# LayerNorm of token blocks 2 and 3 moved into the x1 stage, the order of early loads changed, and the first square split

**Profile.** How to read it: one execution, slowest core, us unless ns; L and a number is a source line. 1 busy time by engine, 2 the same in 40 slices (tenths; PEclk the granted TensorE clock), 3 DMA queues, 4 the chain that set the end, 5 groups by cost and what they waited for, 6 DMA issues and landing times.

```text
span 865.8 us, 12100 instructions
## 1 busy us (share of the span) xinstructions
PE 841.6 (97%) x3938; PEld 392.4 (45%) x3938; DVE 460.4 (53%) x582; ACT 384.0 (44%) x455; POOL 238.6 (28%) x175
## 2 busy tenths in 40 slices
PE   4899999999999999999999999999999999999998
PEld 4434544444444444444444444444444444444443
DVE  5997756877777575577777158762121122122112
ACT  8977855777777000477777201123203302311320
POOL 2474713222222000222222224433303302311320
PEclk9999999999999999999999999999999999999999
DMA  9983022244432632122220526760120001001001
GB/s 311 353 219 109 1 73 56 78 97 109 97 101 79 157 105 85 38 73 73 73 73 11 209 56 142 146 154 0 26 89 7 1 36 36 0 12 61 0 0 48
DMA packets 57020, 73.54 MB, mean 85 GB/s; under 512 B 38144, under 2 KB 40064, under 8 KB 55328
## 3 DMA queue, kind: packets, MB, share of 16 engines
q1 hardware_dynamic: 56992, 73.18, 30.4%
HBM read 59.81 MB, written 4.96 MB: 75 GB/s over the span
## 4 chain that ended last, share of the span: by engine, by line
PE 91%; DMA 3%; DVE 3%; SPq 1%; ACT 1%; issue 1%; POOL 0%; POOLq 0%; DVEq 0%; ACTq 0%
PE bank L1311 22%; PE bank L1106 18%; PE bank L1107 18%; PE bank L1105 18%; PE lora_bank L1327 10%; DMA lora_split<-hidden_region 1%; DMA hidden_region<-in_wmod 1%; PE bank L1099 1%; PE lora_bank L1175 1%; DMA z_region<-in_codes_a 1%; DVE x_region L718 1%; DMA weights_region<-gates 0%; PE bank L1166 0%; SPq L263 0%; DVE scratch_region L852 0%
## 5 line engine op out<-in xcount | busy, mean ns | idle before, releaser
L465 POOL TENSOR_TENSOR hidden_region<-scratch_region,hidden_region 128x512 f32 x112 | 147.1, 1314 | 502.0 <-ACT hidden_region L582 502.0
L969 DVE SCALAR_TENSOR_TENSOR scratch_region<-bank,scratch_region 128x512 f32<-128x512 f32 x112 | 77.3, 690 | 234.8 <-PE bank L1311 146.1
L1311 PE MATMUL bank<-x_region,dequant_region 128*128 (+1 forms) x896 | 194.0, 379 | 0.0
L538 ACT ACTIVATE dequant_region<-dequant_region 128x1536 f32<-128x1536 f32 (+1 forms) x118 | 177.5, 1544 | 5.3 <-DVE dequant_region L724 3.2
L1105 PE MATMUL bank<-x_region,weights_region 128*128 128x512 f16 x448 | 169.8, 379 | 0.0
L1106 PE MATMUL bank<-x_region,weights_region 128*128 128x512 f16 x448 | 169.8, 379 | 0.0
L1107 PE MATMUL bank<-x_region,weights_region 128*128 128x512 f16 x448 | 169.8, 379 | 0.0
L582 ACT ACTIVATE hidden_region<-scratch_region 128x512 f32 (+1 forms) x112 | 70.4, 629 | 195.8 <-DVE scratch_region L969 195.8
L1311 PEld LDWEIGHTS bank<-x_region,dequant_region 128*128 x896 | 87.6, 98 | 105.8 <-issue 0.3
L1327 PE MATMUL lora_bank<-down_weights_region,hidden_region 128*128 128x512 f16 x448 | 97.5, 379 | 1.0 <-DVE weights_region L1061 1.0
L1105 PE MATMUL bank<-down_weights_region,hidden_region 128*128 128x512 f16 x224 | 84.9, 379 | 0.0
(11 more groups left out here) (132 smaller groups left out, 765.1 us busy)
## 6 DMA issues: line engine op xcount, KB each, us to landing
dequant_region<-in_scales_m SPq DMA_DIRECT2D x28, 384.0 KB, 5.4
z_region<-in_codes_m SPq DMA_DIRECT2D x9, 768.0 KB, 6.7
z_region<-in_codes_a SPq DMA_DIRECT2D x4, 1024.0 KB, 11.4
z_region<-in_x SPq DMA_DIRECT2D x8, 512.0 KB, 3.9
weights_region<-in_x SPq DMA_DIRECT2D x16, 256.0 KB, 2.6
dequant_region<-gates SPq DMA_DIRECT2D x16, 256.0 KB, 6.4
weights_region<-gates SPq DMA_DIRECT2D x16, 256.0 KB, 3.9
out<-weights_region SPq DMA_DIRECT2D x16, 256.0 KB, 2.0
```

Of the source, the lines that this page charges most:

```text
L465: pool.tensor_tensor(dst[:, 1], hidden_row[:, s], dst[:, 0], ALU.subtract).then_inc(hid_lo, 1)
L538: act.activation(dst, dst, ACT.Square, bias=bias, scale=scale).then_inc(sq_ready, 1)
L969: dve.scalar_tensor_tensor(hidden_row[:, s], up_bank[s], scale, hidden_row[:, s], ALU.mult, ALU.mult)\
L1311: last = pe.matmul(bk.rearrange("p (t n) -> p t n", t=4), F_gu[:, 2 * i + s, g, k * P:(k + 1) * P], h2T[:, bass.ds(4 * tg, 4), a, k], star ...
```

**Starting point.**

- median of 3 executions: 870.3 us (867.99 to 870.44)
- the profiled execution: time, span: 867.9 us, 865.8 us
- TensorE matmul busy: 841.6 us, 97%
- VectorE, ScalarE, GpSimd busy: 460.4, 384.0, 238.6 us
- granted TensorE clock, whole span: 1.0

**Computes.**

```python
mod = (silu(c) @ wmod).reshape(8, 6, 1, -1)
sa, ca, ga, sb, cb, gb = (mod[:, i] for i in range(6))
h = layernorm(x) * (1 + ca) + sa
# block 1: W = NF4[codes] * scales, each linear has W and a LoRA pair A, B
q, k, v = lin(h, 0), lin(h, 1), lin(h, 2)
x1 = h + lin((q + k + v) / 3, 3)
d = lin(silu(lin(x1, 4)) * lin(x1, 5), 6)
x = x + ga * (x1 + d)
# block 2: layernorm with sb, cb, gated feed-forward with plain weights, gate gb
```

**Patch.** Seven things are done at once. Lines left out are renamings and moves of the same kind.

1. The codes of unit 0 are loaded and clipped in two halves, and the first square is done in two halves. `lora_hi` moves from ScalarE (after its first square) to VectorE (after the three clips of unit 0).
2. x blocks 0 and 1 and modulation weight 2 are loaded ahead of the LoRA rows; TensorE multiplies weight 2 (`mod_wide(2)`) ahead of `prep_attn(0)`.
3. VectorE does `ln_first(1)` after `attn_low(3)` and no longer modulates block 1; ScalarE modulates block 1 after its last square.
4. The transposes of blocks 2 and 3 follow x1's first and second tile on TensorE; ScalarE modulates block 2 after `x1_high(0, 0)`, VectorE block 3 after `x1_low(0, 1)`.
5. `attn_high(2)` follows square 5 of unit 3 and not square 4.
6. GpSimd's order of low parts, powers and normalisations changes.
7. The squares and products of the first MLP tile, and `ln_first(2)` and `ln_first(3)`, are placed anew among the x1 tiles.

```diff
@@ sync
-            load_codes_a(0)
+            sp.dma_start(codesA[:, 0, 0:2 * H], codes_a[0, :, 0:2 * H]).then_inc(codes_head, 16)
+            sp.dma_start(codesA[:, 0, 2 * H:NU], codes_a[0, :, 2 * H:NU]).then_inc(codesA_in[0], 16)
...
             load_codes_a(2)
+            load_x(0)
+            load_x(1)
+            load_wmod(2)
             sp.wait_ge(lora_out, 64)
...
-            load_x(0)
-            load_x(1)
-            for n in range(2, 4):
-                load_wmod(n)
+            load_wmod(3)
             load_codes_a(3)
@@ gpsimd
             ln_low(0, 0, hT)
+            ln_low(1, 1, hT)
             ln_power(1, 4)
             ln_normalise(1, 0)
             ln_normalise(1, 1)
-            ln_low(1, 1, hT)
             ln_low(2, 2, hT)
             ln_power(2, 4)
+            ln_normalise(2, 0)
             ln_low(3, 3, hT)
-            ln_normalise(2, 0)
             ln_normalise(2, 1)
+            ln_low(4, 4, hT)
             ln_power(3, 4)
             ln_normalise(3, 0)
-            ln_low(4, 4, hT)
             ln_low(5, 5, hT)
@@ scalar
+            def square_first():
+                f, scale, bias, _again = SQUARES[0]
+                dst = sq_a(f, 0)
+                act.wait_ge(clip_head, 1)
+                act.activation(dst[:, 0:2 * H], dst[:, 0:2 * H], ACT.Square, bias=bias, scale=scale)
+                act.wait_ge(clip_done, 1)
+                act.activation(dst[:, 2 * H:NU], dst[:, 2 * H:NU], ACT.Square, bias=bias, scale=scale)\
+                    .then_inc(sq_ready, 1)
...
-                if i == 0:
-                    act.wait_ge(lora_in, 16)
-                    act.activation(lora_hi, lora_raw, ACT.Copy, scale=LS).then_inc(lora_split, 1)
...
                     if i == 4 and u == 2:
                         ln_high(0, 0)
-                    if i == 3 and u == 3:
-                        ln_high(1, 1)
-                    if i == (4 if u == 3 else 6):
+                    if i == (5 if u == 3 else 6):
                         attn_high(u - 1)
-            ln_modulate(2, 2)
+            ln_modulate(1, 1)
             attn_high(3)
...
-            ln_modulate(3, 3)
             x1_high(0, 0)
+            ln_modulate(2, 2)
+            x1_high(0, 1)
             square_m(0, 0)
-            x1_high(0, 1)
+            ln_high(3, 3)
+            x1_high(0, 2)
...
@@ vector
             for f in range(NF):
                 clip_a(0, f)
+            dve.wait_ge(lora_in, 16)
+            dve.tensor_scalar(lora_hi, lora_raw, LS, None, ALU.mult).then_inc(lora_split, 1)
...
             clip_a(3, 1)
-            ln_first(1)
+            clip_a(3, 2)
             attn_low(1)
+            mod_gates()
             product_a(2, 2)
-            mod_gates()
-            clip_a(3, 2)
-            ln_modulate(1, 1)
             product_a(3, 0)
...
             attn_low(3)
-            ln_stats(2, 0)
-            ln_stats(2, 1)
+            ln_first(1)
...
-            ln_moments(2)
             clip_m(0, 0, codesZ)
             x1_low(0, 0)
+            ln_first(2)
             x1_low(0, 1)
+            ln_modulate(3, 3)
             x1_low(0, 2)
...
@@ tensor
             mod_columns(1)
+            mod_wide(2, mod_bank[1])
             pe.wait_ge(put_attn, 96)
             prep_attn(0)
-            mod_wide(2, mod_bank[1])
             mod_wide(3, mod_bank[1])
...
             prep_lora(3)
-            ln_transpose(2, xin[:, 2])
+            fold(2)
             prep_sums(3)
-            fold(2)
             fold_last()
-            ln_transpose(3, xin[:, 3])
...
-                    b = {(1, 0): 4, (1, 1): 5, (1, 3): 6, (2, 0): 7}.get((tg, k))
+                    b = {(0, 0): 2, (0, 1): 3, (1, 0): 4, (1, 1): 5, (1, 3): 6, (2, 0): 7}.get((tg, k))
```

More of the change, by code:

```diff
@@ L173, in ln_bank @@
                 return bank[4:6]
-            if isinstance(L, int) and 4 <= L < NB:
+            if isinstance(L, int) and (L == 2 or 4 <= L < NB):
                 return bank[2:4]
@@ L188, in adaln_kernel @@
         wmod_in = [sem(f"wmod_in{n}") for n in range(6)]
-        codesA_in = [sem("codesA_in0"), sem("codesA_in1")]
+        codesA_in, codes_head, clip_head = [sem("codesA_in0"), sem("codesA_in1")], sem("codes_head"), sem("clip_head")
         tail_used, sq_half, half_used = map(sem, ["tail_used", "sq_half", "half_used"])
@@ L538, in square @@
                 act.activation(dst, dst, ACT.Square, bias=bias, scale=scale).then_inc(sq_ready, 1)
+            def square_first():
[6 more added lines that the diff above has]
+                    .then_inc(sq_ready, 1)
             def square_a(u, i):
+                if (u, i) == (0, 0):
+                    return square_first()
                 square(u, i, sq_a(SQUARES[i][0], u))
@@ L616, in _ @@
             x1_high(0, 0)
+            ln_modulate(2, 2)
+            x1_high(0, 1)
             square_m(0, 0)
-            x1_high(0, 1)
+            ln_high(3, 3)
+            x1_high(0, 2)
             square_m(0, 1)
-            x1_high(0, 2)
+            x1_high(0, 3)
             square_m(0, 2)
-            x1_high(0, 3)
             square_m(0, 3)
-            square_m(0, 4)
             x1_high(1, 0)
@@ L627, in _ @@
             x1_high(1, 1)
-            square_m(0, 5)
+            square_m(0, 4)
             ln_high(5, 5)
             x1_high(1, 2)
-            square_m(0, 6)
+            square_m(0, 5)
             x1_high(1, 3)
@@ L634, in _ @@
             x1_high(2, 0)
+            square_m(0, 6)
             x1_high(2, 1)
@@ L638, in _ @@
             x1_high(2, 3)
+            x1_high(3, 0)
             weights_high(0, 0)
-            x1_high(3, 0)
             square_m(1, 0)
@@ L720, in clip_a @@
             def clip_a(u, f):
+                if (u, f) == (0, 0):
+                    dve.wait_ge(codes_head, 16)
+                    dve.tensor_scalar(sq_a(f, u)[:, 0:2 * H], codesA[:, 0, 0:2 * H], LIMITS[f][0], LIMITS[f][1],
+                                      ALU.max, ALU.min).then_inc(clip_head, 1)
+                    dve.wait_ge(codesA_in[0], 16)
+                    dve.tensor_scalar(sq_a(f, u)[:, 2 * H:NU], codesA[:, 0, 2 * H:NU], LIMITS[f][0], LIMITS[f][1],
+                                      ALU.max, ALU.min).then_inc(clip_done, 1)
+                    return
                 wait(dve, sq_used, NF * u + f - 3)
@@ L850, in ln_modulate @@
                 wait(dve, ln_lo, L - 1)
+                if L == 3:
+                    dve.wait_ge(ln_mod, 3)
                 for k in range(KT):
@@ L937, in x1_low @@
                                          x1T[:, 4 * tg:4 * tg + 4, 0, k], ALU.mult, ALU.subtract).then_inc(x1_lo, 1)
-            ln_moments(2)
             clip_m(0, 0, codesZ)
             x1_low(0, 0)
+            ln_first(2)
             x1_low(0, 1)
+            ln_modulate(3, 3)
             x1_low(0, 2)
+            x1_low(0, 3)
+            x1_low(1, 0)
+            product_m(0, 0, 0)
             ln_first(3)
-            x1_low(0, 3)
-            product_m(0, 0, 0)
-            x1_low(1, 0)
             ln_modulate(5, 5)
             x1_low(1, 1)
+            x1_low(1, 2)
+            x1_low(1, 3)
             product_m(0, 0, 1)
[L951 to L954, removed]
             x1_low(2, 0)
@@ L957, in _ @@
             x1_low(2, 1)
+            product_m(0, 0, 2)
+            add_lora(0, 0)
             x1_low(2, 2)
@@ L1161, in ln_transpose @@
                 pe.wait_ge(ln_xn, 2 * L + 2)
-                wait(pe, ln_mod, 0 if isinstance(L, int) and 3 <= L <= 4 else L)
+                wait(pe, ln_mod, {2: 0, 3: 0, 4: 3}.get(L, L) if isinstance(L, int) else L)
                 for k in range(KT):
@@ L1210, in _ @@
                     if i == 2:
-                        pe.wait_ge(ln_mod, 3)
+                        pe.wait_ge(ln_mod, 2)
                     for h in range(KT):
```

**Effect.** Slower: a run takes 0.71% more time than it did.

The changed kernel takes 875.4 us (median of five, 874.9 to 876.2) against 868.0 us (867.6 to 870.4) for the kernel before on the same chip: a ratio of 1.0071, 95% interval 1.0057 to 1.0085. It is slower by 0.7%, where 868.0 us, 0.3% faster than the 870.3 us known then, was forecast. Executions of one kernel can differ in their mean granted TensorE clock, and the kernel before took 867.1 to 868.6 us at 0.999 to 1.0 and 869.3 to 870.9 us at 0.997 to 0.998.

A forecast was written before the change was run, and what follows sets the result against it. TensorE is full from about 81 us; ahead of x1 the decode on ScalarE and VectorE sets the time. 5.0 - 0.9 - 1.8 = 2.3 us faster, 868.0 us, range 863.5 to 872.0 us.

The forecast's parts named there:

- Step 1: Start of decode: split square and `lora_hi` on VectorE gain 0, as ScalarE already waits for `prep_attn(0)` at 35 us.
- Step 2: Decode ahead of x1: block 1's modulation wait (3.98 us) and copy (1.06 us) leave ScalarE's squares, gaining 5.0 us.
- Step 3: Inside x1: late statistics of blocks 2 and 3 and GpSimd's order make TensorE wait 1.8 us before group 1.
- Step 4: Inside x1: block 2's transposes, done in a hole before, cost about 0.9 us; block 3's were on the path already.
- The way to a slower kernel: Before x1's group 1: GpSimd's normalisations take 9.46 us, not 3.02, adding 6.4 us: 874.4 us; slower by over 0.3%: 0.20.

The follow-up runs named there:

- the split alone: First load, clip and square in halves and `lora_hi` on VectorE, put alone on the kernel before: 870.3 us against 868.6 us, ratio 1.0014.

**Why the prediction was wrong.**

The forecast was 868.0 us, 2.3 us faster than the 870.3 us known of the kernel before; the change made it 7.4 us slower (875.4 against 868.0 us, measured together). The main cause is the early reordering: x, modulation weight 2 and its products ahead of the LoRA rows and the first attention sums (`prep_attn(0)`). Done alone on the kernel before it takes 874.0 us against 868.6, 5.4 us slower, of which about 1 us is a slow stretch of TensorE that the whole change does not have; taken out of the changed kernel it gives back 3.4 us (872.0). The rest is the LayerNorm work inside x1, which costs more there than it gains ahead of it.

- **Step 1, the earlier start counts as nothing.** The prediction saw that ScalarE waits for TensorE's first attention sums at 35 us already, and that these would not come earlier with the modulation product ahead of them; it entered the early part with 0. This is the step that failed: the sums started 9.7 us later (38.40 against 28.68 us), and ScalarE stood idle for 8.31 us. The wait that the prediction read was 0.26 us long, and ScalarE did not wait at all for the first half of the sums, so it had no slack for later sums. The prediction gave no reason why they would not be later: it did not ask when weight 2 and the LoRA rows would land. Loads of 2 MB were put ahead of the rows on a queue that moved 340 GB/s on average from 14 to 40 us, an estimate of 6 us of transfers; the rows then took 7.8 to 8.8 us to land in place of 2.7 to 3.3. Weight 2 landed at 31.8 us, 3.5 us earlier than in the kernel before (35.4 us) but 3.1 us after the moment at which the sums had started there, and the sums now stood behind its products, which ran at about half pace after 5.27 us of idle TensorE: eight took 6.61 us, and the next eight 3.63 us. With TensorE's order alone put back the kernel stayed at 876.5 us, as the rows themselves landed only at 35.5 us: the order of the loads was enough for the loss. The Trainium skill, "DMA: Bandwidth & Descriptors", section "Queues, rings and completion order", says that each DMA engine takes the descriptors of a ring in their order; the landing times agree.
- **Step 2, 5.0 us off ScalarE's path.** ScalarE's path did become shorter, but not the way to x1 by as much. The waits of 3.98 and 0.96 us among the squares went, and from the end of the first `attn_high` to the last square ScalarE took 28.3 us where it took 34.4. But it started that stretch 7.9 us later, so the last square ended 1.8 us late. Even with the early part put back x1 started only 2.3 us earlier than before (78.51 against 80.80 us), though the last square ended 3.6 us earlier (66.4 against 70.0 us). Behind it ScalarE waits 3.22 us for TensorE's last sums, and TensorE has no wait of its own from 29.3 to 73.4 us: ahead of x1 it is now TensorE that sets the time. In the kernel before, TensorE's waits between its first sums and x1 were 4.2 us in all (0.43, 1.71 and 2.08). The forecast gain, 5.0 less 0.9 us, needed nearly all of them to close and no new one to open; they did close, but two new ones opened. TensorE waits 0.69 us for ScalarE's part of the last sums, and then 1.49 us for VectorE's low half of M1, which now stands behind 3.06 us of statistics of blocks 2 and 3. The prediction placed those statistics but did not ask what they delay on VectorE; moved ahead, they left a wait of 0.21 us (870.5 us).
- **Step 3, a wait of 1.8 us before x1's second group.** It was 2.48 us, near in size by luck, as the cause named was wrong. The prediction put it down to late statistics and GpSimd's order. With the statistics moved ahead of the tail the wait stayed at 2.48 us; with VectorE's modulation of block 3 moved ahead of the statistics of blocks 4 and 5 (and GpSimd's low part with it) it fell to 0.79 us. It is VectorE's order: in the changed kernel GpSimd itself stood idle for 0.87 us ahead of block 3's low part. In the kernel with the early part put back this wait cost more than its length: the granted clock fell to 0.50 behind it, 1.6 us more.
- **Step 4, 0.9 us for block 2's transposes.** This held: each block's transposes take 0.87 us inside x1, and block 3's had been on the path already, just ahead of x1.
- **The way to a slower kernel** named a near number, 874.4 us, for a reason that did not come about: GpSimd's four normalisations took 5.28 us, not 9.46, and were not what TensorE waited for.

With both faults mended, the early part put back and block 3's modulation first, the kernel took 869.3 us against 868.2 for the kernel before: x1 starts 3.1 us earlier (77.71 against 80.80 us), and the transposes and waits inside x1 use that up. So of the forecast gain nothing is left even then.

What stays open: which of the loads put forward, x or weight 2, costs how much, and what TensorE's order would cost with the loads put back. And taking the early part out of the changed kernel moves x1's start by 4.0 us, while the medians differ by 3.4 us, with the slow stretch of 1.6 us in it, and executions at a mean clock of 1.0 (one of 870.1 us, and a median of 875.3 us) by 5.2 us.

**What to carry to other kernels.**

When loads share one queue, ask of each load moved forward which small load it now stands before, and who waits for that one: here 2 MB of data that were needed later held up 384 KB of rows that the first sums needed. A wait at the head of a chain that all engines share need not be absorbed by idle time further on, as the engines whose slack it would use can be late as well: with the early part alone, ScalarE's later wait of 3.98 us was still 3.83 us long. Before a wait of one engine is counted as gain, look at how long the next engine on the path waits: here TensorE's own waits ahead of x1 came to 4.2 us in all, and new ones of 0.69 and 1.49 us opened. When work moves into a stage that is bound by another engine, follow it on every engine in its order of instructions: the wait that it makes may come from what stands ahead of it, and not from its own inputs.

**What the runs showed of the hardware.**

Idle times of TensorE of little over 2 us were followed by a slow stretch in some executions and not in others. After 2.09 us idle the six sums of unit 3 took 4.54 us at a granted clock of 0.58 in the kernel with the split alone, and 2.84 us at 1.00 after 2.08 us in the kernel before. After 2.49 us the clock fell to 0.50 with the early part put back; after 2.48 us in the changed kernel it stayed at 1.00. Behind the same wait of 2.48 us with the statistics moved ahead, four of ten executions had a mean clock of 0.998 and took 871.6 to 872.8 us, and six at 0.999 or 1.0 took 869.6 to 870.7 us. After 4.41 us, in the kernel with the early part alone, it was 0.50 from 64 to 68 us.

The Trainium skill, "TensorE: Matmul & The Clock Gate", section "Part 1: The HAM clock gate", gives two states of the clock, 1.2 GHz when idle and 2.4 GHz when busy. The trace agrees where a slice is all slow or all fast, at 0.50 and 1.00; the slice at 0.85 with the early part put back holds both, a product of 0.57 us and then products of 0.38 us.

Some stretches early in the kernel do not fit the record of the clock. From 32 to 38 us of the changed kernel it says 1.00 while the products of weight 2 took 6.61 us for eight in place of 3.63, and in the kernel before it says 1.00 from 28 to 30 us while the first three products of the first sums took 1.46 us, where those of unit 1 took 0.81.
